# An edge-softmax graph layer: VectorE's weighing waits for GpSimd's subtraction, masks are made in earlier gaps, TensorE adds lanes

## The edit

`weigh(t, 0)` first waits for `in_rest2`, the count of finished second subtractions. The operations on masks move from behind the loops into loops 109 and 110, ahead of `shift` and `weigh`. For four of the five pieces, TensorE adds the 16 lanes with the identity as weights, and the mask multiplication reads these sums from PSUM.

```diff
+        lane_sums = bank_max
...
+            for c in range(EARLY):
+                pe.wait_ge(f_used, c + 1)
+                num = fins[c].rearrange("p n (i m o) -> p n i m o", m=2, o=FEAT)[:, :, :, 1, :]
+                at = c * PIECE_COLS * FEAT
+                for i in range(FEAT):
+                    mm = nc.tensor.matmul(lane_sums[0:NODE_P, at:at + PIECE_COLS * FEAT], ident[0:NODE_P, 0:NODE_P],
+                                          num[:, :, i, :], start=(i == 0), stop=(i == FEAT - 1))
+                mm.then_inc(f_added, 1)
...
             def weigh(t, half):
                 if not tile(t):
                     return
+                if half == 0 and t + 6 < PREPS:
+                    v_eng.wait_ge(in_rest2, t + 7)
                 v_eng.wait_ge(exp_done, t + 1)
...
+                if t == TILES:
+                    mask_records()
                 weigh(t - 1, 0)
...
                 max_chunks(t + 1)
+                if t == TILES - 1:
+                    index_records()
+                    find_straddles()
                 shift(t)
...
                 V.scalar_tensor_tensor(out=num, in0=den, scalar=2.0, in1=num, op0=ALU.subtract,
                                        op1=ALU.mult).then_inc(f_used, 1)
+                if c < EARLY:
+                    return
                 v_eng.wait_ge(f_used, c + 1)
                 for half in (8, 4, 2):
...
-            link(V.tensor_tensor(f, f, bc(whole_mask[0:n, :], 2, [n, NODE_COLS, FEAT]), ALU.mult))
+            early, some = EARLY * PIECE_COLS, NODE_COLS - EARLY * PIECE_COLS
+            link(V.tensor_tensor(f[:, early:, :], f[:, early:, :], bc(whole_mask[0:n, early:], 2, [n, some, FEAT]), ALU.mult))
+            v_eng.wait_ge(f_added, EARLY)
+            link(V.tensor_tensor(f[:, 0:early, :], lane_sums[0:n, 0:early * FEAT].rearrange("p (j f) -> p j f", f=FEAT),
+                                 bc(whole_mask[0:n, 0:early], 2, [n, early, FEAT]), ALU.mult))
```

More of the change, by code:

```diff
@@ L403, in gnn_kernel @@
         f_used = sem("f_used")
+        f_added = sem("f_added")
         x_landed = sem("x_landed")
@@ L1378, in max_chunks, with index_records, find_straddles, mask_records @@
                                 max4[:, 2:4, :, :].rearrange("p g i o -> p (g i) o"), ALU.max).then_inc(max_ready, 1)
+            def index_records():
+                same = r_weight[:, 0, 1:RECORDS]
+                link(V.tensor_tensor(same, rec_node[:, 1:RECORDS], rec_node[:, 0:RECORDS - 1], ALU.is_equal))
+                link(V.tensor_scalar(r_weight[0:1, 1, 0:RECORDS - 1], r_weight[0:1, 0, 1:RECORDS], SKIP, None, ALU.mult))
+                link(V.memset(r_weight[0:1, 1, RECORDS - 1:RECORDS], 0.0))
+                V.tensor_tensor(rec_idxrow[:, :], r_weight[0:1, 1, :], rec_node[0:1, :], ALU.add).then_inc(recidx_ready, 1)
+            def find_straddles():
+                n, cols = NODE_P, NODE_COLS
+                link(V.scalar_tensor_tensor(out=tmp[0:n, 0:cols], in0=chunk0_of[0:n, :], scalar=-1.0,
+                                            in1=num_chunks_of[0:n, :], op0=ALU.add, op1=ALU.add))
+                link(V.tensor_copy(end_i[0:n, 0:cols], tmp[0:n, 0:cols]))
+                link(V.tensor_scalar(end_i[0:n, 0:cols], end_i[0:n, 0:cols], 7, None, ALU.arith_shift_right))
+                link(V.tensor_scalar(start_i[0:n, 0:cols], chunk0_of_i[0:n, :], 7, None, ALU.arith_shift_right))
+                link(V.tensor_tensor(straddles[0:n, :], start_i[0:n, 0:cols], end_i[0:n, 0:cols], ALU.not_equal))
+                link(V.scalar_tensor_tensor(out=patch_mask[0:n, :], in0=straddles[0:n, :], scalar=-1.0,
+                                            in1=has_edges_of[0:n, :], op0=ALU.mult, op1=ALU.mult))
+                link(V.scalar_tensor_tensor(out=whole_mask[0:n, :], in0=straddles[0:n, :], scalar=1.0,
+                                            in1=has_edges_of[0:n, :], op0=ALU.subtract, op1=ALU.mult))
+            def mask_records():
+                v_eng.wait_ge(sums_ready, 2 * (TILES - 2))
+                same = r_weight[:, 0, 1:RECORDS]
+                for k in range(3):
+                    link(V.memset(r_masks[:, k, :], CUT if k < 2 else 0.0))
+                link(V.tensor_copy(r_masks[:, 2, 1:RECORDS], same))
+                link(V.tensor_scalar(r_masks[:, 0, 1:RECORDS], same, 1.0, -CUT, ALU.subtract, ALU.mult))
+                link(V.tensor_copy(r_masks[:, 1, 0:RECORDS - 1], r_masks[:, 0, 1:RECORDS]))
+                v_eng.wait_ge(recidx_ready, 1)
             def shift(t):
@@ L1413, in _ @@
                     need.then_inc(pieces_ready, 1)
[L1416 to L1440, removed]
+            n = NODE_P
             v_eng.wait_ge(recmax_ps, 8)
```

## What the kernel has to compute

```python
w_m = (efeat @ W_msg + b_msg).reshape(E, in_f, -1)
w_a = (efeat @ W_attn + b_attn).reshape(E, in_f, -1)
h_src = feat[src][:, :, None]
e1 = w_m * h_src
e2 = w_a * h_src
seg_max = jax.ops.segment_max(e2, dst, num_segments=N)
ex = jnp.exp(e2 - seg_max[dst])
denom = jax.ops.segment_sum(ex, dst, num_segments=N)
attn = ex / denom[dst]
ft = jax.ops.segment_sum(e1 * attn, dst, num_segments=N)
return ft.sum(axis=1)          # then x = _layernorm(x + this, axis=-1)
```

## Where the time went without the edit

| what | value |
|---|---|
| median of three runs | 1497.74 us |
| profiled execution, its span | 1500.08 us, 1498.3 us |
| VectorE busy | 1457.0 us, 97% |
| TensorE busy | 1313.9 us, 88% |
| GpSimd busy | 1049.3 us, 70% |
| ScalarE busy | 1035.4 us, 69% |
| starts of VectorE's scan (L1353), early | 138.03 and 149.87 us |
| starts of the same scan, later | 308.00 and 320.31 us |
| starts of GpSimd's `rest1` (L653), early | 123.63, 136.37 and 148.21 us |
| VectorE's weighing in the early loops | 1.21 to 1.22 us each |
| VectorE's second weighing and chunk maximum, no `rest` beside them | 1.21 and 0.67 us |
| extra small operations of VectorE in loop 10 (L1403 to L1412) | 218.65 to 221.13 us |
| a gather that is not held, and the time between two | 0.94 and 0.30 us |
| gathers held at 129.62 and 131.90 us | 1.98 and 1.96 us |

### Its profile

How to read it: one execution, slowest core, us unless ns; L and a number is a source line. 1 busy time by engine, 2 the same in 40 slices (tenths; PEclk the granted TensorE clock), 3 DMA queues, 4 the chain that set the end, 5 groups by cost and what they waited for, 6 DMA issues and landing times. The chain is left out here.

```text
span 1498.3 us, 21574 instructions
## 1 busy us (share of the span) xinstructions
PE 1313.9 (88%) x5815; PEld 684.8 (46%) x5815; DVE 1457.0 (97%) x1380; ACT 1035.4 (69%) x2108; POOL 1049.3 (70%) x1028
## 2 busy tenths in 40 slices
PE   4569999999999999999999999999999999999950
PEld 2334544444444444444444444444444455555430
DVE  8879999999999999999999999999999999999988
ACT  5247777777777777777777777777777777676642
POOL 6788788888888888888888888888888841128011
PEclk9659999999999999999999999999999999999975
DMA  2344555555444444444445444444444432238230
GB/s 56 67 104 118 145 133 146 168 171 160 126 129 127 126 125 125 125 126 126 130 128 126 128 130 132 128 126 126 128 127 126 128 115 89 90 105 216 78 95 11
DMA packets 178941, 182.18 MB, mean 122 GB/s; under 512 B 50222, under 2 KB 133395, under 8 KB 178822
## 3 DMA queue, kind: packets, MB, share of 16 engines
q1 hardware_dynamic: 147622, 163.81, 34.6%
q0 software_dynamic: 31200, 17.00, 10.0%
HBM read 87.18 MB, written 93.39 MB: 121 GB/s over the span
## 5 line engine op out<-in xcount | busy, mean ns | idle before, releaser
L632 POOL DMA_INDIRECT split<-x_parts,edge_src x784 | 807.9, 1030 | 233.9 <-issue 218.6
L1052 PE MATMUL bank_pair<-em,row_onehot 128*128 128x512 f32 x1760 | 850.7, 596 | 0.8 <-ACT sum_rows L859 0.8
L1343 DVE TENSOR_TENSOR em<-bank_prod,h_rows 128x1024 f32<-128x1024 f32 x440 | 513.4, 1205 | 12.0 <-PE bank_prod L1038 9.6
L1052 PEld LDWEIGHTS bank_pair<-em,row_onehot 128*128 128x128 f32 x1760 | 316.1, 190 | 203.3 <-issue 166.1
L1361 DVE TENSOR_TENSOR em<-em 128x1024 f32<-128x1024 f32 x209 | 276.3, 1323 | 2.3 <-ACT em L818 2.3
L1038 PE MATMUL bank_prod<-w_rows,partsT 100*128 100x512 bf16 x880 | 268.9, 387 | 3.8 <-DVE em L1343 3.7
L1386 DVE TENSOR_TENSOR em<-em,bank_max 128x2048 f32<-128x2048 f32 x110 | 250.2, 2275 | 3.7 <-ACT node_max L850 3.6
L818 ACT ACTIVATE em<-em 128x2048 f32<-128x2048 f32 x110 | 210.8, 1916 | 0.9 <-DVE em L1386 0.9
L859 ACT COPY sum_rows<-bank_pair 128x512 f32<-128x512 f32 x220 | 128.7, 585 | 107.5 <-PE bank_pair L1052 107.5
L1038 PEld LDWEIGHTS bank_prod<-w_rows,partsT 100*128 100x128 bf16 x880 | 80.0, 100 | 190.2 <-issue 179.7
L842 ACT COPY chunk_fwd<-bank_max 128x512 f32<-128x512 f32 x110 | 64.5, 586 | 134.2 <-PE bank_max L980 134.2
(11 more groups left out here) (273 smaller groups left out, 1319.7 us busy)
## 6 DMA issues: line engine op xcount, KB each, us to landing
sums<-sum_rows SPq DMA_DIRECT2D x110, 512.0 KB, 3.0
rec<-split_records SPq DMA_DIRECT2D x220, 144.0 KB
split_records<-split SPq DMA_DIRECT2D x97, 288.0 KB, 2.1
mask<-tile_table SPq DMA_DIRECT2D x110, 192.0 KB, 3.3
split<-x_parts,edge_src POOLq DMA_INDIRECT x784
rel<-tile_table SPq DMA_DIRECT2D x110, 64.0 KB, 2.9
spare<-in_features SPq DMA_DIRECT2D x97, 64.0 KB
sums<-zeros SPq DMA_DIRECT2D x20, 256.0 KB
```

The costliest lines, as they stand in the source:

```text
L632: return nc.gpsimd.indirect_dma_start(out, None, src, bass.IndirectOffsetOnAxis(idx, 0))
L1052: mm = nc.tensor.matmul(sums_bank(t, g)[:, :], row_onehot[:, t % RING, g, :], em[:, t % RING, s * GROUPS + g, :, :, :].rearrange("p i m o ...
L1343: V.tensor_tensor(em[:, v, 2 * j:2 * j + 2, :, :, :].rearrange("p s i m o -> p s i (m o)"), bank_prod[j % 2][:, :, :].rearrange("p s (i x) ...
```

## Expected

VectorE paces the kernel where the change acts, but with the wait GpSimd's round would become the pace: 1497.7 + 32 (loops) - 5.8 (tail) = about 1524 us, range 1451 to 1540.

## Measured

Slower: a run takes 1.7% more time than it did.

The changed kernel took 1523.8 us, the median of four executions from 1523.14 to 1524.12 us. The kernel before took 1498.16 us beside it, so the ratio is 1.017, with a 95% interval of 1.0153 to 1.0188: 1.7% slower.

A forecast was written before the change was run, and what follows sets the result against it.

The forecast's parts named there:

- The gain: VectorE's second weighing and chunk maximum: the wait takes away 0.48 us of GpSimd's interference per loop.
- the 32 forecast: Loops with GpSimd late: its round of 12.72 us replaces 12.31 over 79 loops, +32 us.
- the tail: Record sums at the end: three pieces at 1.99 us save 6.0, split mask multiplication returns 0.2; -5.8 us.
- its two terms: VectorE's dropped work per piece in the tail: three additions, 1.71 us, and the last one, 0.24 us.
- The moved masks: Masks moved into waits: bring nothing, as the chain there runs through TensorE and a DMA.
- late always: Loop 10's extra work puts GpSimd late; from there VectorE would wait for its second subtraction in each loop.
- the time that the sum started from: The kernel before at 1497.7 us, to which the loop and tail terms were added.
- The other side: Loops: first gather gets access ahead of the weighing, only one held, round fits 11.84 us, kernel 1455 us; faster 0.43.

The follow-up runs named there:

- the two early profiles with these operations in place: Profiled early executions of the changed kernel with the wait taken out (early 1462.10, 1462.64 us) and the kernel before with the wait alone added (early 1462.92, 1465.82 us).
- four late profiles: Profiles of the kernel before, the changed kernel twice, and the changed kernel with two copies behind the wait; late times 1497.3 to 1500.4, 1523.0 to 1526.5, 1487.3 to 1488.6 us.
- the early execution: Profiled execution of the changed kernel with only the new wait of the weighing taken out; its early executions took 1462.10 and 1462.64 us.

## Afterwards

### Why the prediction was right

**What sets the time.** In the loops VectorE and GpSimd run side by side. GpSimd makes eight gathers by indirect DMA and two subtractions, and a gather that starts under VectorE's weighing is held. The new wait puts the two subtractions ahead of the weighing, and by this puts the first gathers under it. GpSimd's round then takes 12.67 us, more than VectorE's own 11.84 us, and VectorE waits 0.75 us in each of 79 loops. The kernel before had loops of 12.31 us there. That is the main cause of the 25.6 us. With the wait alone added, the kernel before took 1526.67 and 1527.01 us where it had taken 1498; with the wait alone taken out, the changed kernel took at most 1498.00 us.

**The gain was real and was overpaid.** The prediction said that the wait takes 0.48 us of interference away from VectorE. It did: the second weighing fell from 1.45 to 1.22 us and the chunk maximum from 0.91 to 0.68 us. It also said that two gathers would be held for about 1.03 us each and the round would be some 12.72 us. They were held for 0.99 and 1.00 us. The round was 12.67 us, and the 79 loops cost 30.1 us instead of the 32 forecast. That the holds do it was shown by giving VectorE two small copies behind the wait: the first gather then started with the weighing, the round fell to 12.18 us, and the kernel to 1488.35 us, with more work in it.

**What turns GpSimd late.** Executions take one of two courses. Of 30 executions of the kernel before 20 took 1497.3 to 1500.4 us (late) and 10 took 1463.5 to 1466.3 us (early). In the profile of a late one GpSimd falls some 7 us behind VectorE after loop 10 and the loops take 12.31 us; in the early profiles, all of altered kernels, it keeps its place and they take 11.84 us. The prediction said that VectorE's small operations in loop 10, some 2.5 us of work, put GpSimd late. With them moved to loop 96 all six executions of the changed kernel, wait and all, took about 1457.7 us, and all eleven of the kernel before about 1460.7 us. So they are needed for the late course, and the wait costs nothing without it. What decides between the courses is less sure: in the two early profiles with these operations in place TensorE's granted clock fell to 0.50 for 3.4 us just behind them, VectorE then paused for some 0.3 and 0.7 us, and the next hold of a gather was short. In four late profiles neither happened.

**The step that failed: the tail.** The prediction gave it -5.8 us, as three times the additions that VectorE drops, less 0.2 us, and put no price on TensorE's part. It measured -3.0 us. VectorE's part was right: from a piece's last operation of the division to the next operation there were 3.43 us before and 1.41 after, 2.02 us less (the prediction had 1.99, though its two terms make 1.95). But TensorE adds a piece with 32 matrix passes, about 6.8 us at a granted clock of 0.50 (1.2 GHz), and VectorE has the next one ready after 4.33 us. Four pieces took TensorE from 1483.4 to 1511.0 us, and VectorE waited 2.90 us for the last. The moved masks brought nothing, as forecast: from the last scan but one to the record sums VectorE took 44.14 us before and 44.10 us after. With the additions of the first piece gone too, its wait for the gathered records only grew, from 1.92 to 6.35 us.

**The step that was too sure: late always.** The prediction took it that loop 10 always turns GpSimd late. The kernel before was early in 10 of 30 executions, 33 us below the time that the sum started from. All ten executions of the changed kernel were late, so the forecast time was met; that the four executions of the kernel before, by which forecast and result go, were all late too was partly luck. The other side that the prediction described, only one gather held for long and GpSimd's round inside 11.84 us, at 1455 us, exists: with the operations of loop 10 out of the way it is 1457.7 us.

**How near the sum was.** 1524 against 1523.8 us owes something to luck. In the two profiles the loops came out 2 us below their term and the tail 3 us above its own, and 3.7 us were gained ahead of the loops, for which there was no term. The profiled execution of the kernel before was also 1.9 us above the median. And the side was hardly settled: slower had 0.54, faster 0.43, and the range took in both.

**What holds a gather.** Two gathers that started 0.13 and 0.09 us behind a weighing, an operation with both inputs in SBUF, took 1.93 and 1.94 us. One that started under the subtraction of the node maximum, which has an input in PSUM, took 0.95 us. The Trainium skill, SBUF — State Buffer, section "Who interferes with whom", states that a VectorE instruction with two inputs in SBUF contends with a GpSimd instruction that reads SBUF. The subtractions bear it out: 1.41 us under the weighing and 0.43 us clear of it. The same section of the Trainium skill infers that `tensor_tensor` does not stall the making of descriptors. Here the measurement decides against it: `tensor_tensor` weighings with both inputs in SBUF held indirect-DMA gathers for 1.0 us each, and behind loop 10 a gather was held through a whole row of weighings and maxima, for up to 4.0 us (4.93 instead of 0.94 us).

### What to carry to other kernels

When two engines hinder each other, a wait that sets their order moves the collision, it doesn't remove it: ask what the engine that was let go first does next, and price its round with that in place. If it becomes longer than the other engine's loop, it sets the pace in every loop, here 12.67 us for 12.31. Before comparing a kernel whose engines drift against each other, look whether its times fall in two heaps, and whether one small disturbance, here 2.5 us of work in one loop, decides which; moving it to a later loop was worth 37 us where the change itself lost 26.

### What the runs showed that I had not expected

- The place of GpSimd in the loop is fixed by the holds and keeps itself. Early it is 11.84 us a loop for over 900 us on end, late 12.31 us, with the wait 12.67 us. In the kernel before the courses are 34 us apart, and the late one sets in with three long holds behind loop 10. Early is not one place either: in different profiles GpSimd's first subtraction began 1.66 or 0.39 us ahead of VectorE's scan or 0.85 us behind it, steps of one gather's 1.25 us, and all had loops of 11.84 us.
- A fall of TensorE's granted clock goes with the faster course. Without the wait, four products lost 1.5 us by it at 222 us, and the execution took 1462.10 us where late ones took 1496.82 and 1498.00. The fall comes ahead of the held gather (224.63 us), but whether it is the cause was not tried.
- How long a gather is held differs by more than its place explains. One that began 0.29 us into a weighing took 1.77 us (262.59 us), another with the same lag took 4.61 us (250.75 us). In the early execution the long ones stopped after VectorE's pauses of 0.29 and 0.67 us. But VectorE made no pause between 250.75 and 262.59 us in the kernel before, so a pause can't be the only thing that ends them.
- Sixteen additions by identity matmuls on 125 x 80 values in fp32 took TensorE about 6.8 us at the lower clock level, against 1.95 us for the four operations of VectorE that they replace.
